# Eight experts behind one gate on one core: z of four experts and then y of four, instead of two and two

## The chip, the core and the metric

The kernel runs on one core of a Trainium2 chip. The core has five engines that run beside each other, each with its own queue of instructions in order: TensorE (PE) multiplies matrices and writes the result into PSUM banks, VectorE (DVE), ScalarE (ACT) and GpSimd (POOL) work on tiles, and SyncE (SP) issues DMA transfers here. An engine waits for another through semaphores. PSUM has eight banks of 512 float32 per partition. The metric is the device time of one execution, in microseconds (us).

## The reference

The input is x of shape (16, 64, 56, 56), float32. Channel statistics of every pixel are normalized, a gate per image and channel is found from a few Fourier coefficients through two small layers, and the gated value is added back. Each pixel is then a token of 64 channels that goes through a mixture of experts:

```python
x = x + conv(ln_c(x))                 # conv: v * sigmoid(relu(y @ w1.T) @ w2.T), one factor per image and channel
t = to_tokens(x)                      # 16 images, 3136 tokens each, 64 channels
xf = ln_t(t).reshape(-1, 64)
probs = softmax(xf @ gate_w + gate_b)             # 8 experts
top2_vals, top2_idx = top_k(probs, 2)             # cw: these two weights, else 0
for e in range(8):
    h = gelu(xf @ W1[e] + b1[e])                  # 64 -> 128
    acc += cw[:, e] * (h @ W2[e] + b2[e])         # 128 -> 64
x = from_tokens(t + acc)
```

## The kernel before

Two images of 64 channels fill the 128 partitions; there are 8 such pairs. The 3136 pixels of a pair are cut into 7 chunks of 448 columns. The kernel computes all eight experts on all tokens. So its main work is 8 pairs x 7 chunks x 8 experts = 448 steps, called slots; slot m is expert m % 8 of chunk m // 8.

In slot m the main path is:

- TensorE computes z, the first product, of both images (line 1000: two tiles of 64 rows by 128 columns; each float32 matmul is two instructions). z has two buffers of two banks, used in turn.
- ScalarE applies Gelu to both images in one instruction (line 578) and writes g, which has four buffers. A z waits until the Gelu of two experts earlier is done, as it needs that buffer.
- TensorE computes y, the second product (line 1144: two tiles of 128 rows by 64 columns). y has three banks (YBUF = 3), so y of expert s waits until DVE has emptied that of s - 3.
- DVE empties y with bias and weight, wy = (y + b2) * wb (line 744). wb, the experts' weights spread over partitions, comes by DMA.
- GpSimd adds neighbouring experts (line 560), and DVE joins each sum to x1, the residual (line 825). Then SP stores the chunk.

Before the change TensorE does z of two experts in an even slot and y of two earlier ones in the odd slot behind it.

Beside this path the next pair is prepared: centring (line 1128), variances (lines 1027, 1036, 1039), the gate (1047, 1052), logits (1074) and their transposes (1088, 1097), all through one shared PSUM bank, misc. Each bank use waits until the one before was emptied. ScalarE does most of the emptying, and squares (617), a Tanh (650) and a Square (657) for the routing, in the same queue as the Gelus. Which step stands in which slot is set by hand in a table, schedule(); every engine walks the slots in order and issues what the table has for each. Slots below 0 are the preparation of the first pair, where the row statistics are computed through matmuls with selection matrices (lines 965, 975), a reciprocal root by Newton steps on DVE (lines 712 to 716), and the experts' first weights are centred once ("fold", lines 1009 and 1011, copied to w1c by line 635).

## Time and profile before

| | us |
|---|---|
| median of 3 timed runs (lowest, highest) | 949.26 (948.72, 949.33) |
| the profiled execution | 947.43 |
| its span, first to last instruction | 945.6 |
| PE busy | 897.9 (95%) |
| DVE busy | 627.3 (66%) |
| ACT busy | 558.9 (59%) |
| POOL busy | 525.4 (56%) |

Busy time is a union: matmuls overlap, as two tiles of the array work at once and each instruction's end lies in the next one's time. Rows of the timeline show runs of equal instructions: their start, the time from the first start to the last end, and in brackets the idle time ahead of them with what ended it. The mean clock granted to TensorE was 0.985 of its full 2.4 GHz.

### The profile page before, as it was taken

What the parts mean: (1) busy time and instruction counts of PE and PEld (TensorE: products, weight loads), DVE (VectorE), ACT (ScalarE), POOL (GpSimd) and SP (SyncE); (2) the same over time, 40 slices, a digit from 0 to 9 for tenths busy, and PEclk for the clock granted to TensorE, in tenths of its full rate; (3) what the DMA queues carried; (4) which work ended last, traced back from release to release, by engine and by line L of the source; (5) the groups of instructions that cost most, each with busy time, mean ns of one, the idle gap of its engine ahead of it and who ended that gap; (6) DMA issues with size and microseconds to landing.
All of it is one profiled execution on the core that took longest, in us unless ns stands there. A gap on an engine that the chain in (4) does not pass through costs nothing.

```text
span 945.6 us, 14556 instructions
## 1 busy us (share of the span) xinstructions
PE 897.9 (95%) x4644; PEld 317.4 (34%) x4644; DVE 627.3 (66%) x1181; ACT 558.9 (59%) x736; POOL 525.4 (56%) x467
## 2 busy tenths in 40 slices
PE   7679898889999999999999999999999999899997
PEld 3333232223333333333333333333333333233332
DVE  5457554875579654896469754796559865685555
ACT  4445564456656666566656666566666665465553
POOL 0432387435884377744886467843876457433333
PEclk9879999999999999999999999999999999999999
DMA  6049576598768879498866987589785967478740
GB/s 175 3 121 217 133 164 137 122 219 216 178 143 180 218 168 202 114 215 203 195 159 149 215 200 169 138 190 229 182 177 133 217 146 177 107 169 191 169 95 30
DMA packets 52931, 155.24 MB, mean 164 GB/s; under 512 B 25712, under 2 KB 41592, under 8 KB 45944
## 3 DMA queue, kind: packets, MB, share of 16 engines
q1 hardware_dynamic: 52856, 154.31, 71.1%
q8 instruction: 39, 0.64, 0.3%
q14 instruction: 36, 0.29, 0.1%
HBM read 138.78 MB, written 15.50 MB: 163 GB/s over the span
## 4 chain that ended last, share of the span: by engine, by line
PE 80%; POOL 6%; issue 5%; DVE 4%; DMA 2%; ACT 2%; POOLq 0%; SPq 0%; DVEq 0%; ACTq 0%
PE z L1000 34%; PE y L1144 32%; PE misc L1128 4%; POOL wy L560 2%; POOL r L528 1%; POOL xs L554 1%; PE misc L1074 1%; PE misc L1036 1%; DMA wb<-w_rows 1%; PE misc L1027 1%; PE misc L1039 1%; PE z L1128 1%; DVE wy L744 1%; PE misc L1088 1%; DMA rb<-r_rows 1%
## 5 line engine op out<-in xcount | busy, mean ns | idle before, releaser
L578 ACT ACTIVATE g<-z,b1t 128x896 f32<-128x896 f32 x448 | 441.1, 1004 | 247.0 <-PE z L1000 246.8
L744 DVE SCALAR_TENSOR_TENSOR wy<-y,b2t,wb 128x448 f32<-128x448 f32 x448 | 303.5, 679 | 269.1 <-PE y L1144 264.5
L560 POOL TENSOR_TENSOR wy<-wy 128x448 f32<-128x448 f32 x224 | 289.9, 1296 | 290.5 <-DVE wy L744 290.5
L1000 PE MATMUL z<-xs,w1c 64*128 64x448 f32 x1792 | 402.5, 566 | 8.3 <-ACT g L578 8.2
L1144 PE MATMUL y<-g,w 128*64 128x448 f32 x1792 | 387.2, 553 | 4.7 <-DVE wy L744 4.0
L1000 PEld LDWEIGHTS z<-xs,w1c 64*128 64x128 f32 x1792 | 153.3, 186 | 251.4 <-issue 139.3
L1144 PEld LDWEIGHTS y<-g,w 128*64 128x64 f32 x1792 | 112.8, 137 | 230.8 <-issue 171.3
L825 DVE TENSOR_TENSOR x<-x,wy 128x448 f32<-128x448 f32 x224 | 174.3, 778 | 9.5 <-POOL wy L560 9.1
L502 POOL TENSOR_TENSOR r<-vt,neg_half 128x14 f32<-128x14 f32 (+2 forms) x28 | 68.5, 2452 | 17.6 <-DMA vt<-v_rows 17.6
L554 POOL TENSOR_TENSOR xs<-x,rb 128x448 f32<-128x448 f32 x49 | 56.0, 1155 | 18.6 <-DMA rb<-r_rows 18.5
L528 POOL TENSOR_TENSOR r<-vt,neg_half 128x14 f32<-128x14 f32 (+2 forms) x28 | 66.0, 2372 | 0.0
L538 POOL TENSOR_TENSOR wgt<-wsel,z_rec 112x128 f32<-112x128 f32 (+2 forms) x32 | 15.5, 511 | 48.8 <-DVE wsel L810 48.8
L1128 PE MATMUL misc<-x,cmat 128*64 128x448 f32 x168 | 40.8, 564 | 0.0
L595 ACT ACTIVATE xs<-misc 128x448 f32<-128x448 f32 x42 | 22.9, 544 | 27.1 <-PE misc L1128 27.1
L901 DVE SCALAR_TENSOR_TENSOR x<-xs,gate,x 128x448 f32<-128x448 f32 x49 | 33.2, 677 | 0.0
L886 DVE SCALAR_TENSOR_TENSOR xs<-xs,rb 128x448 f32<-128x448 f32 x49 | 30.0, 612 | 2.8 <-DMA rb<-r_rows 2.8
L617 ACT ACTIVATE sq<-xs 128x448 f32<-128x448 f32 x49 | 28.0, 572 | 0.0
L774 DVE RECIPROCAL rden<-th 112x256 f32<-112x256 f32 (+3 forms) x17 | 24.8, 1459 | 0.1
L495 POOL TENSOR_TENSOR x<-x,wy 128x448 f32<-128x448 f32 x7 | 8.1, 1185 | 27.7 <-ACT wy L586 27.7
L600 ACT ACTIVATE sq<-misc 128x448 f32<-128x448 f32 x42 | 22.6, 538 | 0.0
L646 ACT ACTIVATE lrow<-misc 128x448 f32<-128x448 f32 (+3 forms) x17 | 9.2, 541 | 21.6 <-PE misc L1074 21.6
L1074 PE MATMUL misc<-xs,gw 128*32 128x448 f32 x112 | 17.7, 601 | 3.2 <-POOL xs L554 2.9
(134 smaller groups left out, 371.7 us busy)
## 6 DMA issues: line engine op xcount, KB each, us to landing
wb<-w_rows SPq DMA_DIRECT2D x108, 896.0 KB, 10.5
x<-in_x_dram SPq DMA_DIRECT2D x56, 224.0 KB, 8.7
rb<-r_rows SPq DMA_DIRECT2D x28, 448.0 KB, 5.3
out_dram<-x SPq DMA_DIRECT2D x56, 224.0 KB, 7.7
rb<-r_rows SPq DMA_DIRECT2D x28, 336.0 KB, 4.6
wb<-w_rows SPq DMA_DIRECT2D x12, 224.0 KB, 4.6
v_rows<-vr SPq DMA_DIRECT2D x56, 7.0 KB
v_rows<-vr SPq DMA_DIRECT2D x56, 5.2 KB
```

The lines of the kernel that those rows point to most:

```text
L502: nc.gpsimd.tensor_tensor(r1[:, c0:c0 + n], vt1[:, c0:c0 + n], neg_half[:, 0:n], ALU.pow).then_inc(r1_ready, 1)
L528: nc.gpsimd.tensor_tensor(r2[:, gi, c0:c0 + n], vt2[:, gi, 0, c0:c0 + n], neg_half[:, 0:n], ALU.pow).then_inc(r2_ready, 1)
L554: nc.gpsimd.tensor_tensor(xs[:, r % XBUF, k, :], x1[:, r % XBUF, k, :], rb[:, k * N:(k + 1) * N], ALU.mult).then_inc(xs_ready, 1)
L560: nc.gpsimd.tensor_tensor(wy[:, e, :], wy[:, e, :], wy[:, e - 1, :], ALU.add).then_inc(paired, 1)
L578: nc.scalar.activation(g[:, m % GBUF, :, :], z[:, m % 2, :, 0:N], ACT.Gelu, bias=b1t[:, e:e + 1]).then_inc(gelu_done, 1)
L744: nc.vector.scalar_tensor_tensor(out=wy[:, e, :], in0=y[:, s % YBUF, 0:N], scalar=b2t[:, e:e + 1], in1=wb[:, j % WBUF, e, :], op0=ALU.add, ...
L825: nc.vector.tensor_tensor(x1[:, r % XBUF, k, :], x1[:, r % XBUF, k, :], wy[:, e, :], ALU.add).then_inc(added, 1)
L886: nc.vector.scalar_tensor_tensor(out=xs[:, r % XBUF, k, :], in0=xs[:, r % XBUF, k, :], scalar=1.0, in1=scales, op0=ALU.mult, op1=ALU.mult, ...
L901: nc.vector.scalar_tensor_tensor(out=x1[:, r % XBUF, k, :], in0=xs[:, r % XBUF, k, :], scalar=gate[:, 0:1], in1=x1[:, r % XBUF, k, :], op0 ...
L1000: last = nc.tensor.matmul(z[:, s % 2, i, 0:N], w1c[part, e, :], xs[part, r % XBUF, k, :], start=True, stop=True)
L1128: last = nc.tensor.matmul(center1_bank(r, k)[part], cmat[:, part], x1[:, r % XBUF, k, :], start=True, stop=True)
L1144: last = nc.tensor.matmul(y[i * C:(i + 1) * C, s % YBUF, 0:N], w2[:, e, :], g[:, s % GBUF, i, :], start=True, stop=True)
```

## The change

TensorE does z of four experts and then y of the same four: in slots with m % 4 == 3 it computes y of m - 3 to m (the first four experts are still done two and two). z keeps its two buffers and y its three banks. ScalarE empties the shared bank one slot after TensorE has filled it, not in the same slot, and the routing's Tanh and Square stand behind that in their slot. In the first pair, DVE adds the gated value of chunks 0 to 3 itself, ScalarE scales only chunks 4 to 6 for GpSimd's add, the square of the means (u_row) is taken after pair 1's chunks, the fold goes to banks of y and waits for fewer chunks, and routing steps have other slots. In the last chunk, DVE adds all eight experts to x1 itself, without GpSimd's pair sums.

```diff
+FINAL = CH * PAIRS - 1
...
+AHEAD = 4
...
+        if k >= AHEAD:
+            at["scaled", 0, k] = -88
...
-                        ("logits", (-80, -76, 6)), ("turn_l", (-78, 0, 8)),
-                        ("turn_ahead", (-73,)), ("weights", (-69, 3, 16)), ("turn_w", (1, 4, 17)),
+                        ("logits", (-80, -76, 8)), ("turn_l", (-78, 0, 10)),
+                        ("turn_ahead", (-73,)), ("weights", (-69, 5, 18)), ("turn_w", (0, 6, 19)),
...
-                    if r == 0:
-                        pool.wait_ge(gated, k + 1)
+                    if r == 0 and k >= AHEAD:
+                        pool.wait_ge(gated, k + 1 - AHEAD)
...
-                if 0 <= s < BODY * PAIRS and s % NE in SUMMED:
+                if 0 <= s < NE * FINAL and s % NE in SUMMED:
...
+        def emptied(m, what):
+
+            return due(m, what) if m < 0 else due(m - 1, what) if m > 1 else due(m, what) if m == 0 else []
...
-                for r, _ in due(m, "rows2"):
+                for r, k in due(m, "scaled"):
                     act.wait_ge(gate_ready, 1)
-                    for k in range(CH):
-                        if k == 4:
-                            act.wait_ge(rows2_psum, 3)
-                            nc.scalar.activation(u_row, y[:, 2, 0:HALF], ACT.Square).then_inc(mean_squared, 1)
-                        nc.scalar.activation(wy[:, k, :], xs[:, 0, k, :], ACT.Copy, scale=gate[:, 0:1]
-                                             ).then_inc(gated, 1)
-                for r, k in due(m, "center1") + due(m, "take1"):
+                    nc.scalar.activation(wy[:, k, :], xs[:, 0, k, :], ACT.Copy, scale=gate[:, 0:1]).then_inc(gated, 1)
+                for r, k in emptied(m, "center1") + due(m, "take1"):
...
+                for r, _ in due(m, "combine_rows"):
+                    act.wait_ge(rows2_psum, 3)
+                    nc.scalar.activation(u_row, y[:, 2, 0:HALF], ACT.Square).then_inc(mean_squared, 1)
...
+                e = m - NE * FINAL - OUT_LAG - 1
+                if 0 <= e < NE:
+                    dve.wait_ge(wy_ready, NE * FINAL + e + 1)
+                    if e:
+                        dve.wait_ge(last_added, e)
+                    last_x = x1[:, (PAIRS - 1) % XBUF, CH - 1, :]
+                    nc.vector.tensor_tensor(last_x, last_x, wy[:, e, :], ALU.add).then_inc(last_added, 1)
...
-                    pe.wait_ge(xc_ready, 2 * CH)
-                    pe.wait_ge(sq1_ready, 2 * CH)
+                    pe.wait_ge(xc_ready, CH + 3)
+                    pe.wait_ge(sq1_ready, CH + 3)
                     for h in range(2):
-                        nc.tensor.matmul(z[:, 0, h, 0:4 * F], cmat[:], w1[:, 4 * h:4 * h + 4, :].rearrange("p e f -> p (e f)"),
+                        nc.tensor.matmul(y[:, h, 0:4 * F], cmat[:], w1[:, 4 * h:4 * h + 4, :].rearrange("p e f -> p (e f)"),
                                          start=True, stop=True)
...
+        def outputs(m):
+
+            if m == 1:
+                return (0, 1)
+            if m == 3:
+                return (2, 3)
+            if m % 4 == 3 and 0 < m < BODY * PAIRS:
+                return range(m - 3, m + 1)
+            return ()
...
-                if m % 2 and 0 <= m - OUT_LAG < BODY * PAIRS:
-                    for s in (m - OUT_LAG, m - OUT_LAG + 1):
-                        e = s % NE
+                for s in outputs(m):
+                    e = s % NE
```

How TensorE's rows stand, in slots 44 to 55, where pair 1 is routed; x4 on z or y is two experts of two images each, misc the shared bank. Before:

```order
L1000 MATMUL z<-xs,w1c 128x448 x4
L1074 MATMUL misc<-xs,gw 32x448 x3
L1144 MATMUL y<-g,w 64x448 x4
L1000 MATMUL z<-xs,w1c 128x448 x4
L1088 MATMUL misc<-idf,lrow 112x96 x4
L1144 MATMUL y<-g,w 64x448 x4
L1000 MATMUL z<-xs,w1c 128x448 x4
L1144 MATMUL y<-g,w 64x448 x4
L1000 MATMUL z<-xs,w1c 128x448 x4
L1097 MATMUL misc<-idf,wgt 128x112 x2
L1144 MATMUL y<-g,w 64x448 x4
```

The same place in the changed kernel, where 1036 is z's line, 1182 is y's and 1113, 1127, 1136 are those on the shared bank:

```order
L1036 MATMUL z<-xs,w1c 128x448 x8
L1113 MATMUL misc<-xs,gw 32x448 x3
L1182 MATMUL y<-g,w 64x448 x8
L1036 MATMUL z<-xs,w1c 128x448 x4
L1127 MATMUL misc<-idf,lrow 112x96 x4
L1036 MATMUL z<-xs,w1c 128x448 x4
L1182 MATMUL y<-g,w 64x448 x8
L1036 MATMUL z<-xs,w1c 128x448 x4
L1136 MATMUL misc<-idf,wgt 128x112 x2
L1036 MATMUL z<-xs,w1c 128x448 x4
L1182 MATMUL y<-g,w 64x448 x8
```

Two y groups of two became one of four behind four z. A step on the shared bank from an early slot of the four now stands between the z pairs, one from a late slot behind the fourth z.

TensorE again, in the first pair, from the second row sums (965, later 1001) to the second spread (975, later 1011); 1027 and 1064 are the variances of pair 1, 1009 and 1045 the fold. Before:

```order
L965 MATMUL y<-xs,wb 32x224 x14
L1027 MATMUL misc<-sq,hsel 32x448 x7
L1009 MATMUL z<-wb,cmat 128x512 x2
L1011 MATMUL y<-gw,cmat 128x8
L975 MATMUL z<-wb,idf 64x224 x16
```

And in the changed kernel:

```order
L1001 MATMUL y<-xs,wb 32x224 x14
L1064 MATMUL misc<-sq,hsel 32x448 x4
L1045 MATMUL y<-wb,cmat 128x512 x2
L1048 MATMUL y<-gw,cmat 128x8
L1064 MATMUL misc<-sq,hsel 32x448 x3
L1011 MATMUL z<-wb,idf 64x224 x16
```

The fold moved ahead of the second variance and from banks of z to banks of y, which the spread's first half doesn't use.

ScalarE after the first Gelu, where wgt_t is the first chunk's weights for their spread, th and ex the routing of chunks 1 and 2. Before:

```order
L578 ACTIVATE g<-z,b1t 128x896 x2
L650 ACTIVATE th<-dist 112x128
L657 ACTIVATE ex<-rden,neg_one 112x128
L676 ACTIVATE wgt_t<-misc 64x112
L681 ACTIVATE wb<-misc 128x448
```

And in the changed kernel:

```order
L594 ACTIVATE g<-z,b1t 128x896
L678 ACTIVATE wgt_t<-misc 64x112
L594 ACTIVATE g<-z,b1t 128x896
L683 ACTIVATE wb<-misc 128x448
L683 ACTIVATE wb<-y 128x448
L687 ACTIVATE th<-dist 112x128
```

The copy of the first chunk's weights moved from behind the two routing steps to right behind the first Gelu.

## Rows read from the trace of the kernel before

**Rows 1.** The page, busy time of each engine with its share of the span.
```profile
PE 897.9 (95%) x4644; PEld 317.4 (34%) x4644; DVE 627.3 (66%) x1181; ACT 558.9 (59%) x736; POOL 525.4 (56%) x467
```
**Rows 2.** Timeline of one steady stretch: start, us, engine, line, operation, tiles, count, [idle].
```profile
302.72 1.77 PE L1000 MATMUL z<-xs,w1c 64*128 64x448 f32 x8
...
303.79 1.91 ACT L578 ACTIVATE g<-z,b1t 128x896 f32<-128x896 f32 x2 [1.46 <-PE z L1000]
...
304.43 1.72 PE L1144 MATMUL y<-g,w 128*64 128x448 f32 x8
...
306.08 1.77 PE L1000 MATMUL z<-xs,w1c 64*128 64x448 f32 x8
```
**Rows 3.** Timeline of the last chunk.
```profile
935.79 3.23 PE L1144 MATMUL y<-g,w 128*64 128x448 f32 x16
...
936.88 0.68 DVE L744 SCALAR_TENSOR_TENSOR wy<-y,b2t,wb 128x448 f32<-128x448 f32 x1 [1.55 <-PE y L1144]
...
942.53 0.63 DVE L825 TENSOR_TENSOR x<-x,wy 128x448 f32<-128x448 f32 x1 [1.02 <-POOL wy L560]
```
**Rows 4.** Timeline, a place where z did wait for a Gelu.
```profile
815.98 1.89 ACT L578 ACTIVATE g<-z,b1t 128x896 f32<-128x896 f32 x2
...
817.02 1.10 PE L1000 MATMUL z<-xs,w1c 64*128 64x448 f32 x4 [2.49 <-ACT g L578]
```
**Rows 5.** Groups by line: count, busy us, mean ns of one, idle before.
```profile
L578 ACT ACTIVATE g<-z,b1t 128x896 f32<-128x896 f32 x448 | 441.1, 1004 | 247.0 <-PE z L1000 246.8
...
L617 ACT ACTIVATE sq<-xs 128x448 f32<-128x448 f32 x49 | 28.0, 572 | 0.0
...
L650 ACT ACTIVATE th<-dist 112x256 f32<-112x256 f32 (+3 forms) x17 | 6.3, 374 | 13.8 <-DVE dist L765 13.8
...
L901 DVE SCALAR_TENSOR_TENSOR x<-xs,gate,x 128x448 f32<-128x448 f32 x49 | 33.2, 677 | 0.0
```
**Rows 6.** Timeline of TensorE, two z with a centring matmul behind the first.
```profile
333.73 1.77 PE L1000 MATMUL z<-xs,w1c 64*128 64x448 f32 x8
...
337.84 1.77 PE L1000 MATMUL z<-xs,w1c 64*128 64x448 f32 x8
```
**Rows 7.** Timeline of the first pair, by engine: DVE, GpSimd, ScalarE, TensorE.
```profile
32.60 0.39 DVE L852 TENSOR_TENSOR wb<-wb 128x224 f32<-128x224 f32 x1 [0.66 <-ACT wb L585]
...
33.34 1.20 DVE L714 TENSOR_TENSOR wb<-wb 128x224 f32<-128x224 f32 x1
...
27.24 4.44 POOL L495 TENSOR_TENSOR x<-x,wy 128x448 f32<-128x448 f32 x4 [26.22 <-ACT wy L586]
33.13 3.64 POOL L495 TENSOR_TENSOR x<-x,wy 128x448 f32<-128x448 f32 x3 [1.45 <-ACT wy L586]
...
32.14 0.36 ACT L585 ACTIVATE wb<-y 128x224 f32<-128x224 f32 x1 [3.37 <-PE y L965]
...
43.55 1.08 ACT L635 ACTIVATE w1c<-z 128x512 f32<-128x512 f32 x2 [2.94 <-PE y L1011]
...
39.86 3.54 PE L1009 MATMUL z<-wb,cmat 128*128 128x512 f32 x4
...
44.78 1.06 PE L975 MATMUL z<-wb,idf 32*64 32x224 f32 x32 [1.26 <-ACT w1c L635]
```
**Rows 8.** Timeline of ScalarE in the first slots.
```profile
53.47 1.01 ACT L578 ACTIVATE g<-z,b1t 128x896 f32<-128x896 f32 x1 [1.44 <-PE z L1000]
...
57.83 0.40 ACT L657 ACTIVATE ex<-rden,neg_one 112x128 f32<-112x128 f32 x1 [1.28 <-DVE rden L774]
58.14 0.24 ACT L676 ACTIVATE wgt_t<-misc 64x112 f32<-64x112 f32 x1
```
**Rows 9.** Busy time in stretches: us; PE, PEld, DVE, ACT, POOL; PEclk; DMA.
```profile
53.30:66.80 13.50, 10.12 (x52) 5.17 (x51) 6.08 (x21) 5.97 (x9) 1.26 (x5) 0.50 0.53 127
...
150.00:210.00 60.00, 50.34 (x240) 16.95 (x244) 42.59 (x88) 29.67 (x38) 28.63 (x28) 0.97 0.71 159
...
800.00:830.00 30.00, 26.40 (x126) 8.66 (x124) 20.64 (x35) 13.46 (x17) 11.73 (x12) 0.94 0.46 108
```

More of the change, by code:

```diff
@@ L618, in slot @@
                                          ).then_inc(sq2_ready, 1)
-                for r, q in due(m, "var1"):
+                for r, q in emptied(m, "var1"):
                     n = ROUNDS[q][1]
@@ L625, in slot @@
                                          bias=eps1[0:32 * n, :]).then_inc(v1_ready, 1)
-                for r, gi in due(m, "var2"):
+                for r, gi in emptied(m, "var2"):
                     k0, n, cols = group(r, gi)
@@ L681, in slot @@
                     nc.scalar.activation(wb[:, 0, e, :], spread_w_bank(e)[:, 0:N], ACT.Copy).then_inc(w_spread, 1)
+                for r, gi in due(m, "route1"):
+                    k0, n, cols = group(r, gi)
+                    act.wait_ge(dist_ready, group_no(r, gi))
+                    nc.scalar.activation(th[:, 0:cols, :], dist[:, 0:cols, :], ACT.Tanh, scale=1.0 / EXP_ARG
+                                         ).then_inc(th_ready, 1)
+                for r, gi in due(m, "route3"):
+                    k0, n, cols = group(r, gi)
+                    if group_no(r, gi) == 1:
+                        act.wait_ge(setup_pool, 4)
+                    act.wait_ge(rden_ready, group_no(r, gi))
+                    nc.scalar.activation(ex[:, 0:cols, :], rden[:, 0:cols, :], ACT.Square, scale=2.0, bias=neg_one[:]
+                                         ).then_inc(ex_ready, 1)
             for m in range(FIRST, LAST):
@@ L896, in slot @@
                 for r, k in due(m, "add1"):
[L897 removed]
+                    if r == 0 and k >= AHEAD:
                         continue
```

87 lines of the change are left out of this document (42 added, 45 removed), and 6 rows, old and new, of the table sooner.

## The prediction, made before the changed kernel had run

> **What bounds the kernel now.** I read the page first: TensorE is busy 95% of the span, the next engine 66% [rows 1]. So what counts is the time between one group of z on TensorE and the next. Second I read the timeline of one steady stretch of TensorE and ScalarE [rows 2]. The reader is to see that a pair of experts costs 3.36 us from z to z (302.72 to 306.08): 1.71 until its y starts (304.43), 1.65 more until the next z. ScalarE starts the first Gelu 1.07 after the z (303.79); two in a row take 1.91, and as one takes 1.00 [rows 5], the second starts 0.91 after the first. Third, the tail [rows 3], the only place where four experts' y already follow each other: x16 takes 3.23, x8 takes 1.72 [rows 2], so an expert that follows its own kind costs (3.23 - 1.72) / 2 = 0.755. Two z and two y at that rate are 3.02, so the two changes between z and y cost 3.36 - 3.02 = 0.34 per pair. Fourth, I read busy time by stretch [rows 9]: behind the first 100 us TensorE is idle mainly in two places, 9.7 us in 150:210 and 3.6 in 800:830; nearly everywhere else the next matmul is ready. Last, the beginning, where the chain is DVE and ScalarE [rows 7, 8].
>
> **Four and four: the steady groups.** Per four experts TensorE changes kind twice, not four times: 0.34 saved, if nothing waits. But z has two buffers, and z of expert m+2 waits for the Gelu of expert m (L1000's wait, not changed). Until now a y group lay between them; now nothing does. Count from the z's start: Gelu m runs 1.07 to 2.07. A z that waits for a Gelu starts 0.05 after its end: the Gelu that starts at 815.98 ends at 816.97, and the z starts at 817.02 [rows 4]. So the third z starts at 2.12, where TensorE would be free at about 1.61 (1.71 less the change of 0.10). Gelu m+1 starts at 1.98, ends at 2.98, and the fourth z starts at 3.03. A z from standstill to the y behind it takes 1.71 - 0.755 = 0.95, so y starts at 3.98. Four y take 1.65 + 2 x 0.755 = 3.16. The group costs 7.14 and cost 2 x 3.36 = 6.72: **0.42 lost** where 0.34 was to be won. From below: if the fourth z's weights are hidden, 0.10 less, 0.32; from above, a second 0.10 on the third z, 0.52. I take 0.42.
>
> A rule speaks against the change here: the Trainium skill, TensorEngine Tiling (Array Packing), PSUM Bottleneck, says that tiles speed up TensorE and not the emptying of its banks, which may then bind. The rows agree: 0.755 for z against a Gelu of 0.91 to 1.00. The same page, Key Properties, says that a change of tile mode drains the array; by that alone a group would gain the 0.34, and its result is the first rival.
>
> How many groups are hit: the order of the changed kernel has 111 groups of four after the first four experts. In 49 of them (one more lies in the first 24 experts) the four z stand together: 49 x 0.42 = **20.6**. In the others a piece on the shared bank stands between the two z pairs. The commonest is the centring matmul (L1128); it goes with y's tiles of 128*64, and z, it, y cost 4.11 (333.73 to 337.84 [rows 6]) against 3.36, so 0.75. It covers the wait of 0.51. Two such groups had changes z-y-z-y and now z-misc-z-misc, the same number: 8.22 before and after. Short pieces (0.1 to 0.4 us) cover part and save one change; I take 0 for all of them, with bounds of -0.17 and +0.25 each, -10 to +15 in all.
>
> What ScalarE does between Gelu m and Gelu m+1 now delays the fourth z. In the new order 13 squares (0.572) and 13 Tanh (0.374) [rows 5] stand in that place. Each starts 0.1 before the Gelu ahead ends, so 13 x 0.47 + 13 x 0.28 = **9.8**. Emptying the shared bank a slot later puts it behind Gelu m+1 or m+3, where only y of m+2 or m+3 waits, 1.5 to 2.3 us after the y's start: nothing.
>
> **DVE.** y has three banks, so y of m+3 waits for the emptying of y of m. DVE starts that 1.09 after the y's start (936.88 against 935.79) and takes 0.68 [rows 3]: 1.77. The fourth y is due at 3 x 0.755 = 2.27. Slack 0.5, where there was a whole pair before. The joins are hidden, as they stand behind the first emptying. I put 3 for routing stretches (bounds 0 and 22, the third rival).
>
> **The first pair.** In the chain DVE waits until ScalarE has squared the means (32.14 + 0.36), goes on at 32.60, and does the reciprocal root. Its first full steps take 1.20 each (33.34) where one of that size took 0.39 (32.60); beside them GpSimd adds three chunks at 1.21 each (33.13, 3.64) [rows 7]. ScalarE now scales these three first, without the square ahead of them, so GpSimd does them where it did its first four (from 27.24) and is done before 31. Without them beside it the root's three slow steps are 3 x 0.81 = 2.4 shorter, and it ends at about 37.2: eleven steps from 32.60, each some 0.42 behind the last. The fold stood at 39.86, behind ScalarE's seven scalings, four chunks of pair 1 and both variances; its copy w1c (43.55, 1.08) let the second spread start at 44.78 [rows 7]. Now it writes banks of y, needs three chunks alone, and can start about 1 us behind the sums that end at 32.1. With the 3.54 it took, w1c is there at 37.8. So the spread starts when the root is done, at 37.3, and only its second half needs w1c. Gain 44.78 - 37.3 = **7.4** (bounds 5 and 7.5). DVE's four adds of x, new on it, are 2.7 at 0.677 [rows 5], 4.8 if each waits for one of GpSimd's: from 27 they end at 29.7 to 31.8. Three steps of 0.4 then stand before the one at 32.60, so 0.4 of the gain may be lost.
>
> The Trainium skill, SBUF — State Buffer, Who interferes with whom, says that a DVE instruction with two inputs in SBUF and GpSimd's reads exclude each other for a whole instruction. The 1.20 beside 1.21 agrees; by it the adds end at 31.8 and the gain is 7.0.
>
> Next, w of the first chunk: ScalarE's copy of it stood at 58.14, behind a Square at 57.83 that had waited 1.28 for DVE's routing of the next chunks [rows 8]. Now it stands right behind Gelu 0, which started at 53.47, so at about 54.6 where the trace has 58.1; the transpose ahead of it takes some of that, and I count 3 us. Of the waits for routing that follow up to expert 24 the new slots take some away and add others (w of the second chunk is asked for three slots later): 2 more. Together **5** (bounds 0 and 10; the lower if TensorE stays at its lower level, 0.50 granted, 1.2 GHz, as in 53.3:66.8 [rows 9]).
>
> **The last chunk.** The last join waited 1.02 for GpSimd's pair sum; that goes, and DVE adds eight times itself. From y's start at 935.79 DVE begins at 936.88 and does four emptyings and five adds, each some 0.60 behind the last: 942.3 against 943.16 (942.53 + 0.63) [rows 3]. Gain **1** (0 to 1.2).
>
> **Old waits.** The 13 us of idle time in the two stretches [rows 9] come behind chains that don't run on TensorE. Slots that last longer give these chains time. I take 6 back (bounds 0 and 13).
>
> **Sum:** 20.6 + 9.8 + 3 - 7.4 - 5 - 1 - 6 = +14. The profiled execution took 947.43 (span 945.6), so 961.4. That execution is 1.8 below the median of the timed runs, 949.26; with the same difference the timed kernel would be at 963. I give 962, between the two.
>
> **Rivals.**
> - The change does what it says and the wait isn't there: 49 groups win 0.34 (-16.7), with head, tail and old waits -19: 912. For it: TensorE is 95% busy and the changes cost 0.34. Against: the wait stands in the code, and the Gelu's 1.07 to 2.07 is in the rows. 7%.
> - The wait costs what I say, but the first pair wins all that its bounds allow and the old waits go: 33.4 - 3 (DVE) - 17.5 - 1.2 - 13 = -1, and with 0.10 less per group -6: 941 to 947 (forecast on the other side: faster). For it: the old waits stand right behind the first pair. Against: it needs most bounds on one side at once, though they share a cause, a beginning that held up more than I see. 15%; another 6% for a draw.
> - DVE becomes the bound: the third bank of y holds up y of m+3 as soon as DVE is more than 0.5 late when y of m is done, which a reciprocal of 1.4 us or a wait for ScalarE's Tanh can do. If half of the 111 groups lose 0.4 more: +22, 984. Against: DVE is busy 66% [rows 1], and its work before that point has the whole z phase. 10%.
>
> **How the numbers follow.** Forecast 62%, with its own range 952 to 973 (bounds of 0.32 to 0.52 per group are -5 and +5, of the first pair 7 either way). Range 941 to 980: it takes in the second rival and half of the third's. What counts as no change is 0.2%, 1.9 us. Faster: 7 + 13 and a little of the forecast's lower end, 0.21; same 0.06; slower 0.73.
>
> **What would show it.** Right: a bare steady group takes 7.1 (not 6.4 or 6.7), TensorE is idle before its third z with ScalarE's Gelu as releaser, and groups with centring between stay at 8.22; the second spread starts at about 37; the last join ends 6.5 after the last y group's start. Wrong: no idle before the third z; or the idle time stands before y with DVE as releaser; or TensorE's granted clock falls in the steady part because of the new gaps.

## The result and the profile after

The changed kernel takes 981.54 us (median of 6 runs, 976.56 to 982.98) against 949.3 us of the kernel before on the same chip: a ratio of 1.0318 as estimated from the single runs, with a 95% interval of 1.0284 to 1.0352 (the two medians alone would give 1.034). It is slower, as predicted, but by 32 us and not by 13, and 1.5 us outside the range. Its profiled execution took 977.07 us with a span of 974.3; before, the span was 945.6. So 28.7 us of span are to be explained, where the forecast's sum had 14. The profiled execution is one of the two faster ones of the six; the other four took 4.4 to 5.9 us more.

The page of the changed kernel: engines' busy time, then three groups by line (count, busy, mean, idle before, releaser). It answers to [rows 1, 5].

```profile
PE 904.7 (93%) x4644; PEld 317.8 (33%) x4644; DVE 643.8 (66%) x1189; ACT 542.1 (56%) x732; POOL 520.2 (53%) x459
...
L594 ACT ACTIVATE g<-z,b1t 128x896 f32<-128x896 f32 x448 | 431.6, 1006 | 365.3 <-PE z L1036 365.3
...
L1036 PE MATMUL z<-xs,w1c 64*128 64x448 f32 x1792 | 415.9, 576 | 25.0 <-ACT g L594 23.7
...
L1182 PE MATMUL y<-g,w 128*64 128x448 f32 x1792 | 369.0, 549 | 16.2 <-DVE wy L758 15.5
```

TensorE is busy 904.7 us, where it was 897.9, and its share has fallen from 95% to 93%. z waits 23.7 us for Gelus, y 15.5 for VectorE's emptying of its banks. The first was forecast, the second only in part.

A bare group of four (no piece on the shared bank stands between its z), in the last pair (timeline of TensorE and ScalarE), answers to [rows 2, 4]:

```profile
932.86 1.77 PE L1036 MATMUL z<-xs,w1c 64*128 64x448 f32 x8
...
933.93 1.90 ACT L594 ACTIVATE g<-z,b1t 128x896 f32<-128x896 f32 x2 [3.10 <-PE z L1036]
...
934.99 1.92 PE L1036 MATMUL z<-xs,w1c 64*128 64x448 f32 x8 [0.36 <-ACT g L594]
936.06 1.91 ACT L594 ACTIVATE g<-z,b1t 128x896 f32<-128x896 f32 x2 [0.23 <-PE z L1036]
936.84 3.23 PE L1182 MATMUL y<-g,w 128*64 128x448 f32 x16
...
940.00 1.40 PE L1036 MATMUL z<-xs,w1c 64*128 64x448 f32 x6
```

Read the starts. The third z comes 2.13 behind the first (forecast 2.12) and stands idle for the Gelu; y comes 3.98 behind it (forecast 3.98); the next group 7.14 (forecast 7.14, before 6.72).

The first pair, by engine, answers to [rows 7]:

```profile
33.30 0.39 DVE L875 TENSOR_TENSOR wb<-wb 128x224 f32<-128x224 f32 x1
...
33.78 1.98 PE L1045 MATMUL y<-wb,cmat 128*128 128x512 f32 x4
...
35.93 1.09 ACT L649 ACTIVATE w1c<-y 128x512 f32<-128x512 f32 x2 [1.37 <-PE y L1048]
...
37.89 1.06 PE L1011 MATMUL z<-wb,idf 32*64 32x224 f32 x32 [1.12 <-DVE wb L730]
```

The second spread starts at 37.89 instead of 44.78, and its releaser is now the root (DVE), no longer w1c. The last chunk answers to [rows 3]:

```profile
965.39 3.23 PE L1182 MATMUL y<-g,w 128*64 128x448 f32 x16
966.48 0.69 DVE L758 SCALAR_TENSOR_TENSOR wy<-y,b2t,wb 128x448 f32<-128x448 f32 x1 [2.00 <-PE y L1182]
...
970.47 1.35 DVE L849 TENSOR_TENSOR x<-x,wy 128x448 f32<-128x448 f32 x2
```

The last join ends 6.43 behind the y's start (forecast 6.5), and GpSimd's wait is gone.

**Where the 28.7 us came from.** The start of z for every fourth expert was read from both traces and compared. After less before:

| | expert 0 | 8 | 36 | 64 | 444 | span |
|---|---|---|---|---|---|---|
| changed kernel | -6.87 | -8.66 | -6.57 | +1.66 | +30.68 | +28.7 |

The beginning won 7 to 9. Between experts 36 and 64, where pair 1's second normalization and routing are prepared, 8.2 went. From 64 to 444 it is 29.0, and the end gave 2.0 back. In the steady part the same groups lose the same in each of the pairs 2 to 5, counted from 0 (us, before and after, by the slot in the pair, 0 to 55, at which the group starts): slot 0 6.72 and 7.66; 4 7.27 and 7.73; 12 8.35 and 9.24; 16 7.47 and 7.89; 44 7.19 and 8.45; 52 6.72 and 7.44; the centring groups 20 to 32 unchanged at 8.22 to 8.36.

Slots 12 and 52 hold a square or a Tanh beside the Gelu's wait, as forecast. Slots 44 and 0 held something else too. The timeline of slot 44, VectorE and TensorE:

```profile
511.31 0.36 DVE L767 TENSOR_TENSOR lg<-misc,gb 112x192 f32<-112x192 f32 x1 [1.56 <-PE misc L1127]
...
514.37 0.68 DVE L758 SCALAR_TENSOR_TENSOR wy<-y,b2t,wb 128x448 f32<-128x448 f32 x1
...
515.10 0.97 PE L1182 MATMUL y<-g,w 128*64 128x448 f32 x4 [0.37 <-DVE wy L758]
516.58 0.60 PE L1182 MATMUL y<-g,w 128*64 128x448 f32 x2 [0.50 <-DVE wy L758]
```

VectorE waits 1.56 us for the transposed logits, with two emptyings of y queued behind it; it comes late to the emptying at 514.37, and the third bank holds up y. And in pair 1 (TensorE and VectorE):

```profile
148.32 1.72 PE L1113 MATMUL misc<-xs,gw 128*32 128x448 f32 x8 [4.96 <-POOL xs L566]
...
167.43 0.97 PE L1182 MATMUL y<-g,w 128*64 128x448 f32 x4 [3.21 <-DVE wy L758]
...
194.41 0.68 DVE L758 SCALAR_TENSOR_TENSOR wy<-y,b2t,wb 128x448 f32<-128x448 f32 x1 [6.79 <-DMA wb<-w_rows]
195.15 1.76 PE L1182 MATMUL y<-g,w 128*64 128x448 f32 x4 [4.23 <-DVE wy L758]
```

Three waits of 12.4 us, none of which TensorE itself ends; before, the longest three in this place were 2.89, 2.28 and 1.71. The last line shows one thing more: this y takes 1.76, the one at 167.43 took 0.97. TensorE had stood idle for 4.23, and the granted clock fell (columns as in [rows 9]):

```profile
150.00:210.00 60.00, 49.56 (x227) 17.16 (x228) 39.99 (x85) 28.33 (x38) 24.56 (x24) 0.92 0.66 150
...
193.40:200.10 6.70, 4.95 (x14) 1.77 (x16) 3.98 (x8) 1.34 (x2) 1.13 (x1) 0.50 1.00 208
```

From 193.4 to 200.1 it is 0.50, the level of 1.2 GHz; before, the same steps (193.4 to 204.1) ran at 1.00.

### The profile page after: what moved, and what is told of

The parts are those of the page before. It is cut to its first block, busy times and chain, and to the rows that moved or that the text cites. A ratio compares the mean times of both kernels' runs of the same rounds, so it can differ in the third digit from the quotient of the medians.

```text
span 974.3 us, 14560 instructions
## 1 busy us (share of the span) xinstructions
PE 904.7 (93%) x4644; PEld 317.8 (33%) x4644; DVE 643.8 (66%) x1189; ACT 542.1 (56%) x732; POOL 520.2 (53%) x459
## 4 chain that ended last, share of the span: by engine, by line
PE 66%; issue 9%; DVE 8%; ACT 7%; DMA 5%; POOL 4%; SPq 1%; DVEq 0%; ACTq 0%; POOLq 0%
PE y L1182 28%; PE z L1036 27%; ACT g L594 5%; PE misc L1167 3%; DVE wy L758 3%; POOL xs L566 2%; POOL wy L572 1%; DMA v_rows<-vr 1%; PE misc L1073 1%; PE misc L1113 1%; DMA rb<-r_rows 1%; DVE xs L912 1%; DMA wb<-w_rows 1%; PE misc L1076 1%; PE misc L1064 1%
## 5 line engine op out<-in xcount | busy, mean ns | idle before, releaser
L594 ACT ACTIVATE g<-z,b1t 128x896 f32<-128x896 f32 x448 | 431.6, 1006 | 365.3 <-PE z L1036 365.3
L758 DVE SCALAR_TENSOR_TENSOR wy<-y,b2t,wb 128x448 f32<-128x448 f32 x448 | 299.1, 677 | 229.7 <-PE y L1182 222.9
L1036 PE MATMUL z<-xs,w1c 64*128 64x448 f32 x1792 | 415.9, 576 | 25.0 <-ACT g L594 23.7
L572 POOL TENSOR_TENSOR wy<-wy 128x448 f32<-128x448 f32 x220 | 284.6, 1296 | 287.4 <-DVE wy L758 287.4
L1182 PE MATMUL y<-g,w 128*64 128x448 f32 x1792 | 369.0, 549 | 16.2 <-DVE wy L758 15.5
L839 DVE TENSOR_TENSOR x<-x,wy 128x448 f32<-128x448 f32 x220 | 190.0, 863 | 22.1 <-POOL wy L572 21.8
L1182 PEld LDWEIGHTS y<-g,w 128*64 128x64 f32 x1792 | 118.0, 137 | 243.5 <-issue 165.9
L566 POOL TENSOR_TENSOR xs<-x,rb 128x448 f32<-128x448 f32 x49 | 60.9, 1256 | 17.5 <-DMA rb<-r_rows 17.5
L927 DVE SCALAR_TENSOR_TENSOR x<-xs,gate,x 128x448 f32<-128x448 f32 x53 | 38.2, 725 | 0.0
L767 DVE TENSOR_TENSOR lg<-misc,gb 112x256 f32<-112x256 f32 (+2 forms) x16 | 6.1, 382 | 28.7 <-PE misc L1127 28.7
## 6 DMA issues: line engine op xcount, KB each, us to landing
wb<-w_rows SPq DMA_DIRECT2D x108, 896.0 KB, 10.4
```

Source lines behind the costliest of these rows:

```text
L566: nc.gpsimd.tensor_tensor(xs[:, r % XBUF, k, :], x1[:, r % XBUF, k, :], rb[:, k * N:(k + 1) * N], ALU.mult).then_inc(xs_ready, 1)
L572: nc.gpsimd.tensor_tensor(wy[:, e, :], wy[:, e, :], wy[:, e - 1, :], ALU.add).then_inc(paired, 1)
L594: nc.scalar.activation(g[:, m % GBUF, :, :], z[:, m % 2, :, 0:N], ACT.Gelu, bias=b1t[:, e:e + 1]).then_inc(gelu_done, 1)
L758: nc.vector.scalar_tensor_tensor(out=wy[:, e, :], in0=y[:, s % YBUF, 0:N], scalar=b2t[:, e:e + 1], in1=wb[:, j % WBUF, e, :], op0=ALU.add, ...
L839: nc.vector.tensor_tensor(x1[:, r % XBUF, k, :], x1[:, r % XBUF, k, :], wy[:, e, :], ALU.add).then_inc(added, 1)
L927: nc.vector.scalar_tensor_tensor(out=x1[:, r % XBUF, k, :], in0=xs[:, r % XBUF, k, :], scalar=gate[:, 0:1], in1=x1[:, r % XBUF, k, :], op0 ...
```

## Experiments

The times are medians, each ratio is estimated from the single runs against the kernel before on the same chip. Theory at the start: the order of z and y causes the loss. Rivals: the later emptying, or the first pair's chain.

**1. y two and two again, all else of the change kept.**

```diff
-            if m % 4 == 3 and 0 < m < BODY * PAIRS:
-                return range(m - 3, m + 1)
+            if m % 2 and 4 <= m - OUT_LAG < BODY * PAIRS:
+                return (m - OUT_LAG, m - OUT_LAG + 1)
```

> The changed kernel, with y computed two and two again from expert 4 on (three slots behind z, as before); the first pair's edits, the later emptying of the shared bank, the routing slots and the last chunk's joins stay. Theory: the order of z and y is what costs, all of it. Then a bare pair of experts is back at 3.36 us, the fourth z and the fourth y wait for nothing, and of the other edits the tail's 2 us stay and some of the first pair's 7 to 9 us: about 940 to 943 us, 6 to 9 us under the kernel before. Rival: emptying the shared bank a slot later costs by itself, because the next piece on that bank waits for it: 950 us or more, with idle time of TensorE before pieces on the shared bank. Second rival: the first pair's gain is taken back whole by the chains of pair 1 whatever the order is: 947.

953.36 us, 1.0047 [1.0006, 1.0088]; span 945.8. All steady groups but the one at slot 40 are back to before's figures to 0.01, so of the 29.0 us lost behind expert 64, 26.6 go with the order (2.4 stay). But the other edits won nothing. The beginning was 10.5 us ahead at expert 8 and 1.4 at expert 64; 6.6 went in one wait:

```profile
150.34 1.72 PE L1113 MATMUL misc<-xs,gw 128*32 128x448 f32 x8 [8.35 <-POOL xs L566]
```

**2. The kernel before with y four and four alone.**

```diff
+                four = range(m - 3, m + 1) if m % 4 == 3 and 4 < m < BODY * PAIRS else ()
+                if m in (3, 5) or four:
+                    for s in four or (m - OUT_LAG, m - OUT_LAG + 1):
```

> The kernel before, with nothing changed but y: four and four behind four z from expert 4 on. Theory: bare groups take 7.14 instead of 6.72 us as in the changed kernel (49 groups, 21 us), squares and Tanh between two Gelus cost their 10, the late emptying of y's banks some 11; and since the shared bank is now emptied in the same slot, its copies (0.55 each, two with each centring) stand between two Gelus where the slot is the first of four, which adds about 1 us in 4 of a pair's 14 groups, 25 in all: about 1005 to 1015 us. Rival: emptying in the same slot costs nothing, since the piece on TensorE between the z covers it: 985 to 990, with centring groups at 8.2.

1023.13 us, 1.0792 [1.0731, 1.0854]: even more than expected. The centring groups take 9.55 to 9.65 instead of 8.2 to 8.4. One of them, ScalarE and then TensorE:

```profile
608.57 0.54 ACT L595 ACTIVATE xs<-misc 128x448 f32<-128x448 f32 x1 [0.64 <-PE misc L1128]
609.01 0.54 ACT L600 ACTIVATE sq<-misc 128x448 f32<-128x448 f32 x1
609.43 1.91 ACT L578 ACTIVATE g<-z,b1t 128x896 f32<-128x896 f32 x2
...
610.50 1.02 PE L1000 MATMUL z<-xs,w1c 64*128 64x448 f32 x4 [1.02 <-ACT g L578]
```

The Gelu on which the fourth z waits stands behind two copies. With four z in a row the emptying has to move.

**3. Gelu of one image only.** It is half of ScalarE's main instruction; the other image's Gelu is left out, and its y is computed from what lies in the buffer.

```diff
-nc.scalar.activation(g[:, m % GBUF, :, :], z[:, m % 2, :, 0:N], ACT.Gelu, bias=b1t[:, e:e + 1]
+nc.scalar.activation(g[:, m % GBUF, 0, :], z[:, m % 2, 0, 0:N], ACT.Gelu, bias=b1t[:, e:e + 1]
```

> The changed kernel with Gelu taken of one of the two images only, so half of ScalarE's main work is left out (the other image's y is computed from values that lie in the buffer). Theory: the third and fourth z wait for the Gelu; with one of about 0.55 us both waits go, a bare group of four falls from 7.14 to about 6.4 (two changes of kind saved against 6.72), 49 groups give back 37 us: about 940 to 946 us. Squares between Gelus would still cost 0.4 each. Rival: the Gelu is not what binds but the weights of z or the three banks of y; bare groups stay at 7.1 and the time at 975 to 981.

960.03 us, 1.0127 [1.0063, 1.0191]. A bare group:

```profile
914.64 3.53 PE L1037 MATMUL z<-xs,w1c 64*128 64x448 f32 x16
915.71 1.39 ACT L595 ACTIVATE g<-z,b1t 128x448 f32<-128x448 f32 x2 [3.48 <-PE z L1037]
917.47 1.39 ACT L595 ACTIVATE g<-z,b1t 128x448 f32<-128x448 f32 x2 [0.37 <-PE z L1037]
918.10 3.23 PE L1184 MATMUL y<-g,w 128*64 128x448 f32 x16
...
921.26 1.02 PE L1037 MATMUL z<-xs,w1c 64*128 64x448 f32 x4
```

It takes 6.62, not 6.4: half a Gelu takes 0.63. With this the prediction's count gives the third z at 1.07 + 0.63 + 0.05 = 1.75 (the trace has 1.76). The fourth z now waits for nothing, and a pair of z takes 1.71 to its y, so y starts at 3.46 and the next group at 3.46 + 3.16 = 6.62. So the mechanism is shown: the group follows the Gelu to 0.01. The Trainium skill (TensorEngine Tiling (Array Packing), PSUM Bottleneck) says that a packed TensorE may end up bound by what empties its banks; this trace agrees, 7.14 with a Gelu of 1.00 and 6.62 with one of 0.63. The rest of the expected gain went into slots 44 and 0, which now take 8.76 and 8.04: VectorE is even later there.

**4. Squares off the first slot of each four.**

```diff
-at["square2", r, k] = t0 + (56 + k if k < 4 else 59 + k)
+at["square2", r, k] = t0 + (57, 57, 58, 59, 63, 65, 65)[k]
```

> The changed kernel with ScalarE's squares of the second normalization moved off the first slot of each four (to slots 1, 1, 2, 3 and 3, 1, 1 of their groups instead of 0, 1, 2, 3 and 3, 0, 1). Theory: a square between the first and the second Gelu delays the fourth z by 0.47 us; 12 to 13 of them go: 6 us less, about 975 us, and the groups that held one fall by 0.4 to 0.5. Rival: the groups with a piece on the shared bank cover it, or the second square in a slot delays the next Gelu as much: 981, groups as they were.

976.99 us, 1.0308 [1.0254, 1.0362]. Slot 12 falls from 9.24 to 8.80, slot 4 only from 7.73 to 7.53. So a square costs 0.44 in one place, 0.20 in the other.

**5. The transposition of the second logits two slots later.**

```diff
-("turn_l", (90, 96))
+("turn_l", (90, 98))
```

> The changed kernel (y four and four) with one number changed: TensorE's transposition of the second group's logits, and VectorE's step on it, two slots later (third slot of its four, behind the fourth z, instead of the first). Theory: VectorE, in order, stood at that step until TensorE had done the two z and the transposition, so it emptied y of the group before late, and the fourth y waited: the group at slot 44 of each pair took 8.45 us against 7.19 before. Moved, VectorE has emptied all four before it waits: the group falls to 7.2 to 7.6, six pairs give 5 to 7 us, time about 970 to 975. Rival: the third bank of y binds there whatever stands in the queue (joins, routing steps): 8.4 as before, or the loss turns up in the next group; 977 to 982.

975.87 us, 1.0278 [1.0244, 1.0312]. Slot 44 falls from 8.45 to 7.61, exactly the Gelu's 0.42 over before: what stood above it was VectorE's wait, which now reads

```profile
517.00 0.36 DVE L767 TENSOR_TENSOR lg<-misc,gb 112x192 f32<-112x192 f32 x1 [0.46 <-PE misc L1127]
```

**6. The edits of 4 and 5, and the routing steps one slot earlier.**

```diff
-            at[f"route{n}", r, 0] = t0 + 91 + n
-            at[f"route{n}", r, 1] = t0 + 103 + n
+            at[f"route{n}", r, 0] = t0 + 90 + n
+            at[f"route{n}", r, 1] = t0 + 102 + n
```

> The changed kernel (y four and four) with what the runs so far found beside the Gelu's wait taken away: the squares off the first slot of each four, the second group's transposition two slots later, and all routing steps from pair 1 on one slot earlier, so that the Tanh stands in the last slot of a four and not in the first. Theory: per pair 0.64 (squares), 0.84 (slot 44) and 0.3 to 0.6 (Tanh, at slot 52 and 0) go, 12 us over the program, of which pair 1 takes some back: 965 to 971 us. What is left over the kernel before is then the Gelu's wait of 0.42 per bare group, about 21. Rival: the routing one slot earlier makes VectorE late elsewhere; 972 to 978.

968.09 us, 1.0173 [1.0131, 1.0215]. Slots 52 and 0 are at the bare 7.14 (from 7.44 and 7.66). From expert 64 to 444 it loses 19.3 instead of 29.0; what remains is mostly the Gelu's wait.

**7 to 10. Where the beginning's gain goes in the two-and-two kernel.** First guess: pair 1's variance rows wait in the DMA engines behind the weights' loads. Experiment 7 (e5 in a later expectation) takes experiment 1's kernel with all routing steps of the last three chunks one to two slots earlier (weights' store in slot 17 instead of 19; the core of the edit is shown); 8 issues one weights' load behind the rows' store; 9 does both; 10 halves the bytes: it leaves out the loads of the weights of experts 4 to 7 for two chunks.

```diff
-("weights", (-69, 5, 18)), ("turn_w", (0, 6, 19))
+("weights", (-69, 5, 16)), ("turn_w", (0, 6, 17))
-("wstore", (0, 6, 19)), ("repeat", (1, 7, 8, 20, 21))
+("wstore", (0, 6, 17)), ("repeat", (1, 7, 8, 18, 20))
```

> The first run's kernel (changed kernel with y two and two), and the routing of the first pair's last three chunks one to two slots earlier again, their weights' store in slot 17 as before instead of 19. What is open: that run started its first z 6.8 us earlier than before, was 10.5 ahead at expert 8 and 7.5 at expert 36, and lost 6.6 in one wait at expert 40 (before pair 1's logits, for GpSimd's normalized chunk). Theory: pair 1's normalization goes through DRAM, and its small stores stand behind the weights' loads (four of 896 KB, some 17 us of the DMA engines), which the new slots let start only 2.3 us earlier than before; with the store two slots earlier the loads start 3 to 4 us earlier, the wait at expert 40 shrinks by about as much, and the time falls by 3 to 4 us from that run's 945.8 us span. Rival: the wait is bound by GpSimd's or ScalarE's own work, which does not move: 946 again.

```diff
-("repeat", (1, 7, 8, 20, 21))
+("repeat", (1, 7, 8, 20, 23))
```

> The first run's kernel with one number changed: SyncE issues the load of the weights of the first pair's chunk 4 in slot 23 instead of 21, behind the store of pair 1's variance rows (slot 22) instead of ahead of it. Theory: the store then stands behind two loads of 896 KB and not four, lands some 8 us earlier (that run: issued at 106, landed at 123), and the wait at expert 40 (19.29 us for that group where its work is about 8) shrinks by 4 to 8 us; the span falls from 945.8 to about 938 to 942. Rival: not the DMA queue but GpSimd binds, or the load that comes later holds up the emptying of y at expert 32: no gain, 946 or more.

> The two edits before last together: y two and two, the last three chunks' routing earlier, and the load of chunk 4's weights in slot 23 behind the store of pair 1's variance rows. Theory: the gains at expert 40 add as far as the wait goes (11 us of it are idle): span about 935 to 940, 6 to 10 us under the kernel before. Rival: they do not add, or the head start is taken by the next wait (the first weights of pair 1 at expert 56): 943 to 946.

```diff
+                        cut = 2 if j in (3, 4) else 1
-                                     w_rows[r % 2, k, i, :].partition_broadcast(C)
+                                     w_rows[r % 2, k, i, 0:NE * N // cut].partition_broadcast(C)
```

> The first run's kernel (y two and two), in which the weights' loads of the first pair's chunks 3 and 4 bring experts 0 to 3 only, so half of 3.6 MB; experts 4 to 7 of these two chunks are computed with the weights that lie in the buffer, so this part of the computation is left out. Theory: pair 1's variance rows stand behind these loads in the DMA engines (issued at 106 us, landed at 123); with half the bytes they land some 8 us earlier, GpSimd's normalized chunk is ready earlier and the group at expert 40 falls from 19.29 us to 12 to 15; the span falls by 4 to 7 from 945.8. Rival: another leg binds (the store of the reciprocal roots, GpSimd's power steps), the group stays near 19 or the wait goes to expert 56: 944 to 947.

7: 947.66 us, 0.9964 [0.9936, 0.9991]. 8: 946.53, 0.9988 [0.9948, 1.0027]. 9: 949.68, 0.9997 [0.9962, 1.0031]. 10: 947.63, 0.9949 [0.9922, 0.9977]. The transfer behaves as supposed: rows landed 20.9 us behind the issue of the first load in 1 and 7, and 11.4 behind it with half the bytes (load issued at 108.00, rows landed at 119.41). The group at expert 40 shrank from 19.29 to 12.78, 13.84, 13.91 and 10.45. But the time hardly followed: the lead at expert 64 grew from 1.4 us (1) to 3.2 (7), and the slot 40 groups of the second to the sixth pair, 9.0 on average where before had 8.28, used that up. So the load was one leg, and not the one that set the end. Also, 8's profiled execution shows what the starts of runs differ by: the granted clock in the beginning (columns as in [rows 9]; 1.00 is the level of 2.4 GHz, and what lies between 0.50 and 1.00 is a mean of both levels). Experiment 1, then 8:

```profile
20.00:26.00 6.00, 5.46 (x76) 2.82 (x60) 4.59 (x20) 3.83 (x7) 0.00 (x0) 1.00 0.29 43
...
30.00:35.00 5.00, 4.20 (x51) 2.37 (x44) 4.76 (x10) 2.81 (x7) 1.70 (x2) 1.00 0.01 3
```
```profile
20.00:26.00 6.00, 5.38 (x64) 3.00 (x66) 5.14 (x20) 3.56 (x7) 0.00 (x0) 0.61 0.06 3
...
30.00:35.00 5.00, 3.85 (x44) 2.88 (x45) 4.78 (x8) 4.78 (x12) 3.85 (x3) 0.66 0.00 2
```

With 0.61 in 20:26 and 0.66 in 30:35 it starts its first z at 50.30 instead of 45.47.

**11. Experiment 7's kernel, with the shared bank emptied in its own slot again.** Of the change only the first pair's and the last chunk's edits remain (with the first four experts' y and the place of Tanh and Square in their slot).

```diff
-return due(m, what) if m < 0 else due(m - 1, what) if m > 1 else due(m, what) if m == 0 else []
+return due(m, what)
```

> The kernel of e5 (y two and two, first pair's edits, last chunk's joins, routing one to two slots earlier), with ScalarE emptying the shared bank in the slot in which TensorE fills it, as before. So of the change the first pair's and the last chunk's edits alone are left. Theory: in the two-and-two runs the group at slot 40 of pairs 2 to 6 took 8.8 to 10.0 us on average where before had 8.28, because the variance rows leave a slot later and the chain of stores and loads behind them ends later; with the old slot these groups fall back to about 8.3, 3 us over five pairs, and the 3 to 4 us that e5 still had at expert 64 stay: span about 941 to 942, 0.5 to 0.8% under the kernel before. Rival: the waits at slot 40 come from how the transfers fall and not from that slot: 945, no difference from e5.

**944.45 us, 0.9917 [0.9885, 0.995]**: faster than both kernels, than the one before by 0.8%. Span 938.0. The lead over before is 9.4 us at expert 8, 9.0 at 36, 7.5 at 64, 6.7 at 444. So pair 1's chain does not have to take the beginning's gain; the later emptying with the later slots did. How they share it stays open: undoing the slots alone only moved the loss.

**12. The changed kernel without the first pair's and the last chunk's edits.** The kernel before, with the new order of y, the later emptying (below), and the routing slots from slot 0 on.

```diff
-                for r, k in due(m, "center1") + due(m, "take1"):
+                for r, k in emptied(m, "center1") + due(m, "take1"):
-                for r, gi in due(m, "turn_w"):
+                for r, gi in emptied(m, "turn_w"):
```

> The kernel before with y four and four, the shared bank emptied a slot later and the changed routing slots from slot 0 on; the first pair's edits ahead of slot 0 and the last chunk's joins are left as before. Theory: the first pair's 7 us gave the changed kernel next to nothing, since the chain through DRAM of pair 1 took them back between experts 36 and 64; without them the time is 976 to 983 plus the last joins' 1 to 2, so about 978 to 984, and the ten us lost at experts 36 to 64 shrink to 3 to 5. Rival (the forecast's own arithmetic, where each us of the beginning counts): 7 more than the changed kernel, 985 to 990, with the same loss of ten at experts 36 to 64.

992.92 us, 1.0429 [1.0393, 1.0464]. My theory, that pair 1's chain takes the beginning's gain back, falls. At expert 36 it is 5.63 behind before, at 64 it is 15.81: the same loss of 10.2 without any lead to give back. (Its execution had a granted clock of 0.59 in 20:26, where before had 1.00, and its first z is 5.3 us behind before's, nearly as much as 8's is behind 1's.) The changed kernel does profit from the first pair's edits: its first z is 12.2 us earlier than here, of which 5.3 may be that clock. The loss in pair 1 has another cause.

**13 to 15. What in the changed kernel makes it.** The routing slots of 7; the halved loads of 10; the variance rows copied in their own slot.

```diff
-                for r, gi in emptied(m, "var2"):
+                for r, gi in due(m, "var2"):
```

> The changed kernel (y four and four, shared bank emptied later, first pair's edits) with the routing of the first pair's last three chunks one to two slots earlier, their weights' store in slot 17 instead of 19. In every two-and-two run and in the kernel without the first pair's edits pair 1's variance rows landed 20.5 to 21 us after the first of the four weights' loads of 896 KB went out, however early or late TensorE was. Theory: so here too; the loads go out 2 to 4 us earlier than 101.0, the rows land by as much earlier than 121.8, the z of expert 64 starts at 202 to 204 instead of 205.8, and the ten us lost at experts 36 to 64 become 5 to 8: about 974 to 979 us. Rival: the loss at experts 36 to 64 comes from y four and four itself and the slots do nothing: 977 to 982, z of expert 64 at 205 to 206.

> The changed kernel, in which the weights' loads of the first pair's chunks 3 and 4 bring experts 0 to 3 only (experts 4 to 7 of these chunks are computed with the weights that lie in the buffer, so this part of the computation is left out). Theory: with half of the 3.6 MB ahead of them the variance rows land 11 to 12 us after the first load and not 20.8, so near 112 instead of 121.8; the groups at experts 40 and 44 (15.0 and 11.75 us) lose most of their waits, the loss at experts 36 to 64 falls from 10 to 2 to 5 us: about 970 to 976 us. Rival: another leg of the chain (GpSimd, the stores of reciprocal roots, the weights of pair 1) ends at the same time anyway: 977 to 982.

> The changed kernel with one of the later emptyings undone: ScalarE copies the variance rows of the second normalization in the slot in which TensorE fills the bank. Theory: in pair 1 the rows' store waits behind the weights' loads and not for this copy, so rows that are issued 1 to 2 us earlier land at the same time, and z of expert 64 starts at 205 to 206 as before; 977 to 982, no change beyond what runs differ by. Rival: the copy a slot later is what made pair 1's chain late: 2 to 5 us faster, 973 to 978.

981.75 us, 1.034 [1.0295, 1.0385]; 975.07, 1.0279 [1.0246, 1.0312]; 981.61, 1.0332 [1.0308, 1.0357]. In 14 the rows land 8.7 us earlier; SyncE's issues in the changed kernel, then in 14 (vt is the read of the landed rows):

```profile
101.01 2.52 SPq L466 DMA_DIRECT2D wb<-w_rows  x4
...
105.49 4.12 SPq L409 DMA_DIRECT2D v_rows<-vr  x6
121.76 0.36 SPq L415 DMA_DIRECT2D vt<-v_rows  x1
```
```profile
101.27 2.40 SPq L467 DMA_DIRECT2D wb<-w_rows  x4
...
105.73 4.12 SPq L409 DMA_DIRECT2D v_rows<-vr  x6
113.09 0.36 SPq L415 DMA_DIRECT2D vt<-v_rows  x1
```

The wait at expert 40 goes (15.00 to 8.09), and the next group takes 15.41 instead of 11.75: z of expert 64 starts 1.5 earlier, no more. 13 moves it by 0.1, and 15 removes nothing either. What all four-and-four kernels share, and no two-and-two kernel has, are two longer legs of pair 1's chain (us, from the traces): from the start of the routing's result (wsel) to the end of ScalarE's copy of the weights (wgt_t), and from the first emptying with the landed weights to z of expert 64.

| kernel | wsel to wgt_t | landed weights to z 64 |
|---|---|---|
| before | 2.53 | 7.68 |
| 1, y two and two | 2.53 | 8.83 |
| 11, faster than both | 2.52 | 9.24 |
| 2, four and four on before | 5.02 | 10.22 |
| changed; 12; 13; 14 | 5.73; 5.73; 5.74; 5.73 | 11.34; 11.34; 11.34; 11.35 |

The other runs fall on the same two sides: 7 to 10 have 2.52 or 2.53 and 7.68 to 9.26, and 3 to 6 and 15 have 5.22 to 9.47 and 10.19 to 11.34.

The chain of waits names what stands in the first leg; here the changed kernel, then experiment 11 (start, us, what):

```profile
174.82 0.41 DVE wsel L824
...
176.43 0.97 PE y L1182 x4
177.40 0.98 PE z L1036 x4
...
179.31 0.20 ACT g L594
...
180.19 0.36 ACT wgt_t L675
...
180.58 1.82 DMA w_rows<-wgt_t
```
```profile
170.58 0.43 DVE wsel L824
...
171.08 1.12 POOL wgt L550 x2
...
172.33 0.40 PE misc L1136 x2
...
172.75 0.37 ACT wgt_t L675
...
173.13 1.82 DMA w_rows<-wgt_t
```

In the changed kernel the transposition of the weights stands behind the last of four y (which wait for VectorE) and a z pair, and its copy behind Gelus: 3.2 us. Then y of four waits for the weights (4.23 at 195.15), with no z in between: 2.1 to 3.7 us. That is 5.3 to 6.9 of the 8.2 lost from 36 to 64; the rest lies ahead of wsel, where the lead falls from 6.57 to 4.90.

Not all of the second leg is the order's. The y at 195.15 and the z behind it ran at 0.50: this y takes 0.8 more to its z than the one at 176.43, and the Gelu starts 1.92 behind that z and not 1.07. So some 1.6 of the 3.7 are the clock's, an estimate from these starts, and 2.1 the order's. The clock also accounts for 11's 9.24 against 7.68: it was 0.50 there from 193.2 to 196.6, and 1.00 throughout this leg in the kernel before, in 9 and in 10.

The legs are read across kernels that differ in other things too; no run moves the transposition ahead of the four y, or splits the y that waits, in the changed kernel. Two runs bear on it. In 6, wsel starts 2.4 us earlier than in the changed kernel (172.42), but the copy's end comes 1.3 later (181.89), and from 36 to 64 it loses 9.8: an earlier result alone wins nothing. And 2, which is 11.1 us behind by expert 36, loses only 1.3 net from there to 64: its legs are longer by 2.5 each, but its group at expert 40 takes 8.91 where before it took 12.69.

## Why the prediction was right and where it was wrong

- **Four and four, 0.42 per group: right** (2.13, 3.98, 7.14), and experiment 3 shows the Gelu as cause. Centring groups stayed at 8.22 as said, and the granted clock stayed at 1.00 in 300:800. Short pieces at 0: a little too low. With the squares, the Tanh and VectorE's lateness taken off, slots 4, 8, 44 and 48 still lost 0.26, 0.11, 0.42 and 0.08, and slot 36 won 0.15: some 0.7 in a pair and 4 in all.
- **Squares and Tanh +9.8: too high.** Experiments 4 and 6 give 0.20 + 0.44 for the squares and 0.30 for the Tanh at slot 52, so 0.94 in each of six pairs: 5.6 in all. The piece between the z covers part of a square.
- **VectorE +3: too low.** 0.84 at slot 44 (experiment 5) and 0.52 at slot 0 (7.66 less 7.14, experiment 6) are 1.36 in each of five pairs, some 7. This is the third rival's mechanism in 2 of 14 groups. I had counted instructions before the emptying and not VectorE's own waits for TensorE, which become longer when TensorE does four experts in a row. The two misses cancel: 12.6 against 12.8, which is luck. It is luck too that 981.5 lies near that rival's 984: of its 22 us its mechanism gave 7.
- **Emptying a slot later, nothing: right for the steady groups of four and four.** Staying would have cost 1.3 in each centring group (experiment 2).
- **First pair, -7.4: right.** The first z is 6.87 earlier, the spread at 37.89 (forecast 37.3). The root's steps take 0.39 each, as said; DVE's four adds end at 32.11, a little later than the 31.8 of the upper bound, and the step that stood at 32.60 starts at 33.30.
- **First pair, the second term, -5: mis-sized.** TensorE's wait for w of the first chunk fell from 3.38 to 0.44, by 2.9, as forecast; but from expert 0 to 8 only 1.8 came of it, and the groups at 8 and 20 took 0.74 and 1.29 longer: together +0.3 from the first z to expert 24. So the term measured +0.3, not -5: what the new order and slots added outweighed what they took away.
- **Old waits, -6: wrong in pair 1, and there the largest miss.** TensorE's idle time in 150:210 [rows 9] did not shrink, it grew from 9.7 to 10.4 us, and from expert 36 to 64 the kernel lost 8.2. I argued that longer slots give the chain time. But the chain of pair 1 itself passes through TensorE's order (the transposition behind four y, the Gelus ahead of its copy) and became longer by it, and a y that waits for a late weight has no z to do meanwhile; the granted clock, which fell in that wait, made it 1.6 worse. In the later pairs it did go as argued: the group at expert 376 took 13.30 before and 8.53 after, and the six groups at slot 40 from pair 1 on 54.7 and 50.2, although each of them now holds the Gelu's 0.42.
- **Last chunk, -1: right;** the last join ends 6.43 behind its y's start; from the last z on 2.0 are won, 0.9 with y two and two (experiment 1).

By place: up to expert 64 the forecast has -12.4 for the first pair, -4.4 of the old waits (9.7 of 13.3 us stand there) and some +2 for groups, about -15, and measured was +1.7; behind it +29 were forecast and 29.0 - 2.0 = 27.0 measured. So the miss lies in the first 64 experts (behind them 2 less were lost than forecast): 6 in the first pair, nearly all of it in its second term, and 10.6 from expert 36 to 64, where +8.2 stands against some -2.4.

## What to carry over

When work is grouped so that a consumer with two buffers stands against a longer run of its producer, count the consumer's instruction against the producer's: here 0.91 to 1.00 against 0.755 lost more than the saved changes of kind won. The same grouping lengthens every short step that other engines need from the grouped one, so look for the chains (routing, weights) that pass through it, not only at its own steady period. A wait can cost twice: here the clock fell in one of 4.23 us, and that took some 1.6 us more. A gain in the beginning may be worth keeping alone: without the grouping and what it required, the first pair's and the last chunk's edits made the kernel 0.8% faster.

## What the runs showed of the hardware

- The landing of six small stores behind four loads of 896 KB came 20.5 to 21.1 us after the first load was issued, in thirteen kernels (loads issued at 95.3 to 113.2 us, the stores 3.1 to 10.4 behind them), 13.0 with two of the four loads behind the stores (8), and 11.4 and 11.8 with half the bytes: here a small transfer waited for the bytes ahead of it, whenever it was issued.
- Half of a Gelu's columns took 0.63 us, against 1.00 for the whole. (Two halves in a row took 1.39, as the second waited 0.12 for its z.)
- The granted clock in the first pair differs from execution to execution of the same instructions: 1.00, or 0.5 to 0.8 between 20 and 35 us, which delays the first z by up to 5 us. It need not last: 4, 6 and 14 started their first z 4.4 to 4.6 us later than the changed kernel and were within 0.3 of it at expert 8, with a clock of 1.00 in 50:60, where the changed kernel had 0.66. The changed kernel's timed runs lie in two clusters 5 us apart (976.6 to 977.1 and 981.5 to 983.0); that this is the same fall was not shown, as only one of them was profiled.
- In pair 1 the granted clock fell in TensorE's long waits: to 0.50 in 145.6:152.3 (a wait of 4.96) and in 193.4:200.1 (4.23) in the changed kernel, and in 152.3:155.6 (2.89) in the kernel before; in one of 3.21 at 167.43 it did not fall. In the steady part, 300:800, it was 1.00 in both.
